# Value projection in the split form of q and k, with 128 output rows, in a six-layer attention and feed-forward kernel

## The edit

x is transposed with an identity and a shift matrix that are 192 columns wide, in which the first sequence's columns come again behind the second's; so 64 to 191 are the two sequences in swapped order. The plain copy of the transposed x (xsT) is gone; the split parts are 192 columns wide. The weights of the values are split too, in a second pair of GpSimd operations. The values are computed by six fp32r matmuls of 128 output rows: the first head of each pair with the sequences in order, the second with them swapped. Scores and the product with the values follow this layout. TensorE waits for the second part of the split ahead of the layer's first value projection. Four constant loads are added.

```diff
-        wqk_hi = sb("wqk_hi", [P, 2 * INNER], fp32r)
-        wqk_lo = sb("wqk_lo", [P, 2 * INNER], fp32r)
+        wqkv_hi = sb("wqkv_hi", [P, 3 * INNER], fp32r)
+        wqkv_lo = sb("wqkv_lo", [P, 3 * INNER], fp32r)
...
+            for wide, c in ((identw, c_ident), (shiftw, c_shift)):
+                load(wide[:, 0:P], c)
+                load(wide[:, P:XW], c[:, 0:SEQ])
...
-                pool.tensor_copy(wqk_hi[:, :], wcur[:, C_QKV:C_QKV + 2 * INNER]).then_inc(S("w_hi"), 1)
-                hold(pool, S("w_hi"), l + 1)
-                pool.tensor_tensor(wqk_lo[:, :], wcur[:, C_QKV:C_QKV + 2 * INNER], wqk_hi[:, :].bitcast(fp32),
-                                   ALU.subtract).then_inc(S("w_split"), 1)
+                for n in range(2):
+                    part = slice(2 * INNER * n, 2 * INNER + INNER * n)
+                    pool.tensor_copy(wqkv_hi[:, part], wcur[:, part]).then_inc(S("w_hi"), 1)
+                    hold(pool, S("w_hi"), 2 * l + n + 1)
+                    pool.tensor_tensor(wqkv_lo[:, part], wcur[:, part], wqkv_hi[:, part].bitcast(fp32),
+                                       ALU.subtract).then_inc(S("w_split"), 1)
...
-                act.activation(xs_hi[:, par, :], TB[:, 0, 0:P], ACT.Copy).then_inc(S("a_xhi"), 1)
-                act.activation(xsT[:, par, :], TB[:, 0, 0:P], ACT.Copy).then_inc(S("a_xsT"), 1)
+                act.activation(xs_hi[:, par, :], TB[:, 0, 0:XW], ACT.Copy).then_inc(S("a_xhi"), 1)
...
-                mm(TB[0:64, 0, 0:P], xc[:, 0:64], ident[:, :])
-                mm(TB[64:128, 0, 0:P], xc[:, 64:128], shift[:, :]).then_inc(S("a_xT"), 1)
+                mm(TB[0:64, 0, 0:XW], xc[:, 0:64], identw[:, :])
+                mm(TB[64:128, 0, 0:XW], xc[:, 64:128], shiftw[:, :]).then_inc(S("a_xT"), 1)
...
-                            m = mm(SB_[64 * b:64 * b + 64, h, SEQ * r:SEQ * r + SEQ],
+                            m = mm(SB_[64 * b:64 * b + 64, h ^ b, SEQ * r:SEQ * r + SEQ],
...
-                w = wcur[:, c:c + HH * DH].rearrange("p (r h d) -> p r h d", h=2, d=DH)
                 for h in range(2):
-                    for b in range(2):
-                        m = mm(TB[64 * h:64 * h + 64, 1, PAIRS * DH * b:PAIRS * DH * (b + 1)],
-                               xsT[:, par, 64 * b:64 * b + 64], w[:, :, h, :])
+                    dst = TB[:, 1, PAIRS * DH * h:PAIRS * DH * (h + 1)]
+                    seqs = slice(SEQ * h, SEQ * h + P)
+                    mm(dst, xs_hi[:, par, seqs], w_hi[:, :, h, :], start=h == 0, stop=False)
+                    mm(dst, xs_hi[:, par, seqs], w_lo[:, :, h, :], start=False, stop=False)
+                    m = mm(dst, xs_lo[:, par, seqs], w_hi[:, :, h, :], start=False)
...
-                                   probT[64 * h:64 * h + 64, r, 64 * b:64 * b + 64],
-                                   v[64 * h:64 * h + 64, b, r, :])
+                                   probT[64 * s_:64 * s_ + 64, r, 64 * b:64 * b + 64],
+                                   v[64 * s_:64 * s_ + 64, h, r, :])
...
-                pe.wait_ge(S("w_split"), l + 1)
+                pe.wait_ge(S("w_split"), 2 * l + 1)
...
+                pe.wait_ge(S("w_split"), 2 * l + 2)
                 values(0, 0)
...
                 dve.wait_ge(S("a_xhi"), l * TILES + t + 1)
-                dve.wait_ge(S("a_xsT"), l * TILES + t + 1)
-                dve.tensor_tensor(xs_lo[:, par, :], TB[:, 0, 0:P], xs_hi[:, par, :].bitcast(fp32), ALU.subtract).then_inc(S("a_xlo"), 1)
+                dve.tensor_tensor(xs_lo[:, par, :], TB[:, 0, 0:XW], xs_hi[:, par, :].bitcast(fp32), ALU.subtract).then_inc(S("a_xlo"), 1)
```

More of the change, by code:

```diff
@@ L15 @@
 UNITS = 2 * TILES
+XW = P + SEQ
 XH, XD = 16, DM // 16
@@ L61, in gated_flamingo_kernel @@
         shift = sb("shift", [P, P])
+        identw = sb("identw", [P, XW])
+        shiftw = sb("shiftw", [P, XW])
         causal = sb("causal", [P, SEQ])
@@ L139, in gated_flamingo_kernel @@
         xc = sb("xc", [P, DM])
-        xsT = sb("xsT", [P, 2, P])
-        xs_hi = sb("xs_hi", [P, 2, P], fp32r)
-        xs_lo = sb("xs_lo", [P, 2, P], fp32r)
+        xs_hi = sb("xs_hi", [P, 2, XW], fp32r)
+        xs_lo = sb("xs_lo", [P, 2, XW], fp32r)
         sq = sb("sq", [P, 2, HH, DH])
@@ L171, in gated_flamingo_kernel @@
         ATTN_DMAS, MLP_DMAS = 8, 12
-        CONST_DMAS = 19
+        CONST_DMAS = 23
         def vec(a):
@@ L469, in evac_v @@
                 act.wait_ge(S("a_v"), n)
-                act.activation(v[:, :, :, 0:DH], TB[:, 1, :].rearrange("p (b r d) -> p b r d", b=2, d=DH), ACT.Copy).then_inc(S("a_vs"), 1)
+                act.activation(v[:, :, :, 0:DH], TB[:, 1, :].rearrange("p (h r d) -> p h r d", h=2, d=DH), ACT.Copy).then_inc(S("a_vs"), 1)
             def step(l, i, k):
@@ L648, in project @@
                 for n, done in enumerate(("a_q", "a_k")):
-                    mm(dst[:, n, :], xs_hi[:, par, :], part(wqk_hi, n), stop=False)
-                    mm(dst[:, n, :], xs_hi[:, par, :], part(wqk_lo, n), start=False, stop=False)
+                    mm(dst[:, n, :], xs_hi[:, par, 0:P], part(wqkv_hi, n), stop=False)
+                    mm(dst[:, n, :], xs_hi[:, par, 0:P], part(wqkv_lo, n), start=False, stop=False)
                     if n == 0:
                         pe.wait_ge(S("a_xlo"), l * TILES + t + 1)
-                    mm(dst[:, n, :], xs_lo[:, par, :], part(wqk_hi, n), start=False).then_inc(S(done), 1)
+                    mm(dst[:, n, :], xs_lo[:, par, 0:P], part(wqkv_hi, n), start=False).then_inc(S(done), 1)
             def transpose_qk(n):
@@ L682, in values @@
             def values(par, half):
-                c = C_QKV + 2 * INNER + HH * DH * half
-                w = wcur[:, c:c + HH * DH].rearrange("p (r h d) -> p r h d", h=2, d=DH)
+                c = 2 * INNER + HH * DH * half
+                w_hi, w_lo = (w[:, c:c + HH * DH].rearrange("p (r h d) -> p r h d", h=2, d=DH) for w in (wqkv_hi, wqkv_lo))
                 for h in range(2):
-                    for b in range(2):
-                        m = mm(TB[64 * h:64 * h + 64, 1, PAIRS * DH * b:PAIRS * DH * (b + 1)],
-                               xsT[:, par, 64 * b:64 * b + 64], w[:, :, h, :])
+                    dst = TB[:, 1, PAIRS * DH * h:PAIRS * DH * (h + 1)]
[3 more added lines that the diff above has]
+                    m = mm(dst, xs_lo[:, par, seqs], w_hi[:, :, h, :], start=False)
                 m.then_inc(S("a_v"), 1)
@@ L705, in step @@
                 for r in range(PAIRS):
-                    for h in range(2):
+                    for s_ in range(2):
                         for b in range(2):
+                            h = s_ ^ b
                             m = mm(RB[64 * b:64 * b + 64, h, (DH + 1) * r:(DH + 1) * (r + 1)],
-                                   probT[64 * h:64 * h + 64, r, 64 * b:64 * b + 64],
-                                   v[64 * h:64 * h + 64, b, r, :])
+                                   probT[64 * s_:64 * s_ + 64, r, 64 * b:64 * b + 64],
+                                   v[64 * s_:64 * s_ + 64, h, r, :])
                 m.then_inc(S("a_pv"), 1)
```

## What the kernel has to compute

```python
def attn_layer(x, Wqkv, qs, ksc, Wo):          # x: 64 x 64 x 128, shifted by one token in its second half
    qkv = x @ Wqkv                             # Wqkv: 128 x 3072
    q, k, v = jnp.split(qkv, 3, -1)            # 16 heads of 64 each
    q = l2norm(q) * qs;  k = l2norm(k) * ksc   # then the rotary tables
    out = local_attention(q, k, v)             # per head: softmax(q k^T) v under a local causal mask
    return out @ Wo

for i in range(6):
    x = attn_layer(shift_tokens(x), Wqkv[i], q_scale[i], k_scale[i], Wo[i]) + x
    x = ffn_layer(shift_tokens(x), ln_g[i], ln_b[i], W1[i], b1[i], W2[i], b2[i]) + x
```

## Where the time went without the edit

| | |
|---|---|
| time, median of 3 (lowest to highest) | 4205.27 us (4204.09 to 4209.42) |
| profiled execution: span | 4200.2 us |
| busy: TensorE matmul, VectorE, GpSimd, ScalarE | 84%, 88%, 66%, 49% |
| chain that ended last: PE, DVE, ACT, issue | 43%, 39%, 8%, 8% |
| VectorE busy in 600 to 900 us (inside attention) | 293.37 of 300 us |
| TensorE busy in 600 to 900 us | 257.92 of 300 us |
| value projection, matmuls of 256 columns, fp32 | 3,072 records, 424.1 us busy, 1.10 us per unit |
| six fp32r matmuls of q and k of one unit, first start to last end (708.29 to 709.94 us) | 1.65 us |
| weight split of q and k, conversion | 6 times, 1.90 us each |
| one VectorE operation of 512 PSUM columns | 0.69 us |
| two units, from one long qk multiplication to the next (699.85 to 716.66 us) | 16.81 us |

### Profiler output for the unedited kernel

How to read it: one execution, slowest core, us unless ns; L and a number is a source line. 1 busy time by engine, 2 the same in 40 slices (tenths; PEclk the granted TensorE clock), 3 DMA queues, 4 the chain that set the end, 5 groups by cost and what they waited for, 6 DMA issues and landing times.

```text
span 4200.2 us, 119659 instructions
## 1 busy us (share of the span) xinstructions
PE 3507.7 (84%) x47140; PEld 2710.5 (65%) x47140; DVE 3685.1 (88%) x5726; ACT 2046.5 (49%) x3558; POOL 2771.0 (66%) x1669
## 2 busy tenths in 40 slices
PE   4776888888888888888888888888888888888888
PEld 3555666666666666666666666666666666666666
DVE  5887999976999976999986999985999995999994
ACT  2333555543555543555553555553555553555553
POOL 2334777754777754777764777763777773777771
PEclk8887999999999999999999999999999999999999
DMA  1000000000000000000000000000000000000000
GB/s 36 7 27 7 0 0 0 0 22 6 0 0 0 0 22 6 0 0 0 0 16 12 0 0 0 0 0 27 0 0 0 0 0 27 1 0 0 0 0 20
DMA packets 41120, 25.02 MB, mean 6 GB/s; under 512 B 17996, under 2 KB 39504, under 8 KB 40272
## 3 DMA queue, kind: packets, MB, share of 16 engines
q1 hardware_dynamic: 41040, 23.80, 2.0%
HBM read 21.69 MB, written 2.10 MB: 6 GB/s over the span
## 4 chain that ended last, share of the span: by engine, by line
PE 43%; DVE 39%; ACT 8%; issue 8%; DVEq 1%; POOL 0%; SPq 0%; DMA 0%; POOLq 0%; ACTq 0%
PE banks L539 31%; DVE qk L1003 14%; DVE ssq L986 5%; ACT qkT L466 5%; PE banks L661 4%; DVE t L978 4%; DVE o L1034 3%; PE banks L720 3%; DVE t L989 3%; DVE t L988 3%; PE banks L697 2%; ACT xs_hi L447 1%; PE banks L593 1%; DVE x_l L893 1%; DVE xf L1010 1%
## 5 line engine op out<-in xcount | busy, mean ns | idle before, releaser
L354 POOL TENSOR_TENSOR rinv<-rinv,neghalf 128x16 f32<-128x16 f32 x384 | 1123.3, 2925 | 31.9
L360 POOL TENSOR_TENSOR t<-t 128x1024 f32<-128x1024 f32 x372 | 1056.5, 2840 | 0.0
L1003 DVE TENSOR_TENSOR qk<-t,rinv 128x1024 f32<-128x1024 f32 x384 | 848.4, 2209 | 0.0
L470 ACT ACTIVATE v<-banks 128x512 f32<-128x512 f32 x384 | 229.4, 597 | 835.1 <-PE banks L539 835.1
L352 POOL TENSOR_SCALAR rinv<-ssq 128x16 f32<-128x16 f32 x384 | 95.9, 250 | 706.0 <-DVE ssq L986 706.0
L661 PE MATMUL banks<-ident,qk 128*128 128x128 f32 x3072 | 414.1, 278 | 162.6 <-DVE qk L1003 162.6
L978 DVE TENSOR_TENSOR t<-banks,tab 128x512 f32<-128x512 f32 x768 | 495.6, 687 | 50.7 <-ACT sq L454 9.3
L466 ACT ACTIVATE qkT<-banks 128x1024 f32<-128x1024 f32 x384 | 393.1, 1024 | 300.5 <-PE banks L661 300.5
L661 PEld LDWEIGHTS banks<-ident,qk 128*128 128x128 f32 x3072 | 342.7, 142 | 208.8 <-DVE qk L1003 208.8
L986 DVE TENSOR_REDUCE ssq<-sq 128x16 f32<-128x1024 f32 x384 | 465.6, 1213 | 0.0
L539 PEld LDWEIGHTS banks<-wcur,oT 128*128 128x128 f32 x3072 | 404.4, 193 | 54.0 <-ACT oT L482 22.6
(11 more groups left out here) (128 smaller groups left out, 7293.7 us busy)
## 6 DMA issues: line engine op xcount, KB each, us to landing
wcur<-in_L_ffn_Wqkv_dram SPq DMA_DIRECT2D x6, 1536.0 KB, 6.3
wcur<-in_L_ffn_Wo_dram SPq DMA_DIRECT2D x6, 512.0 KB, 7.3
xr<-in_x_dram SPq DMA_DIRECT2D x4, 512.0 KB, 5.8
ctxs<-in_ctx_dram SPq DMA_DIRECT2D x32, 64.0 KB, 1.8
out_dram<-xr SPq DMA_DIRECT2D x8, 256.0 KB, 2.4
wcur<-in_L_ffn_W_dram SPq DMA_DIRECT2D x6, 341.0 KB
wcur<-in_L_ffn_W_dram SPq DMA_DIRECT2D x6, 128.0 KB
wcur<-in_L_ffn_b_dram SPq DMA_DIRECT2D x30, 0.5 KB
```

Of the source, the lines that this page charges most:

```text
L354: pool.tensor_tensor(rinv[:, k, :, :], rinv[:, k, :, :], neghalf[:, :].rearrange("p (a b) -> p a b", a=2), ALU.pow).then_inc(S("a_rinv"), 1)
L360: pool.tensor_tensor(t1[:, k, :, :, :], t1[:, k, :, :, :], t2[:, k, :, :, :], ALU.add).then_inc(S("a_sum"), 1)
L470: act.activation(v[:, :, :, 0:DH], TB[:, 1, :].rearrange("p (b r d) -> p b r d", b=2, d=DH), ACT.Copy).then_inc(S("a_vs"), 1)
L1003: dve.tensor_tensor(qk[:, :, :, :], t1[:, k, :, :, :], rinv[:, k, :, :].unsqueeze(3).to_broadcast([P, 2, HH, DH]), ALU.mult).then_inc(S("a ...
```

## On the chip

The kernel needs nearly the same time, 0.18% more.

The changed kernel takes 4212.69 us (median of 20 runs, 4207.69 to 4217.42) beside 4204.92 us for the kernel before (20 runs, 4201.45 to 4210.22). The ratio is 1.0018, with a 95% interval of 1.0011 to 1.0024: slower by 0.18%. The forecast was 4210 us, no change or slightly slower.

A forecast was written before the change was run, and what follows sets the result against it. The prediction took VectorE and its handover with GpSimd to bound attention. Value-weight splits of 3.4 and 1 us plus loads of 1 us, less about 1 us, gave plus 4.5 us: 4210 us, range 4198 to 4232.

The forecast's parts named there:

- Nothing in the steady part: Attention's repeated units: neither TensorE's shorter value projection nor ScalarE's dropped copy was counted, and VectorE's longer subtraction was expected to vanish.
- TensorE's gain in the value projection: Attention units: value projection falls from 1.10 us to about 0.85 to 1.0 us; counted as nothing, TensorE idles for VectorE.
- VectorE's wider subtraction: Ahead of the multiplication into qk: 128 to 192 columns, about 0.07 us per two units, expected hidden; unhidden 13 us.
- The handover of VectorE and GpSimd: Attention: their large SBUF operations never seem to run together, and this handover decides the length of two units.
- the near 4600 us: Odd units: multiplication loses its 0.15 us lead, lasts 3.29 us, up to 2 us in 192 pairs; slower overall 0.34.
- The split at the layer starts: GpSimd ahead of the first tile copy: 3.4 us in the first layer, 1 us together in the other five.
- The four loads: Constant loads added by the change: may cost 1 us.
- an earlier split of x at the layer starts: Layer starts: x is split earlier, a gain of about 1 us taken off the sum.

## Afterwards

### Why the prediction held, and which of its terms were off

**The main cause.** The change costs 7.8 us, mostly because GpSimd splits the value weights ahead of the first tile copy of each layer, and because four more constant loads lie ahead of the first work. The first layer's copy comes 3.69 us later behind the first part of the split. With the split moved behind the first two copies the ratio to the kernel before fell from 1.0018 to 1.0010, 3.4 us; with the four loads moved behind the others as well it fell to 1.0004, another 2.5 us. That the two together are most of the cost is shown: 0.0014 of the ratio went with them, and an estimate of this difference's interval from those of the two ratios is 0.0011 to each side. The 1.7 us left can't be told from nothing (interval 0.9995 to 1.0013). Each of the two steps is only of the size of its own interval, so what each cause is worth rests on the traces: 3.69 us at the first layer, about 0.13 us at each of five others, and 1.8 us at the start of the kernel.

The forecast of 4210 us, within 0.2% of the kernel before, was met by 4212.69 us, 0.18% above it. It was near the edge: the interval of the ratio, 1.0011 to 1.0024, reaches beyond 0.2%.

**Nothing in the steady part: right, with one cost not counted.** The prediction said that TensorE's gain in the value projection and VectorE's wider subtraction both vanish there. Two units take 16.814 us, 16.818 us before. The projection did become shorter (0.98 us per unit instead of 1.09 us, forecast 0.85 to 1.0 us). The prediction let this gain vanish because TensorE waits for VectorE in every second unit. The trace shows that there was hardly a gain to lose: the transposes of x, now 192 columns wide, take back much of it (about 30 us in the whole kernel, of about 42 us), and TensorE is busy for 257.70 us of 300 us inside attention, 257.92 us before. The subtraction did become longer (0.35 us instead of 0.29 us), but the multiplication behind it waits anyway for GpSimd's addition.

**The handover of VectorE and GpSimd: right, and shown by adding to it.** The prediction said that VectorE's multiplication into qk and GpSimd's addition of two product tensors don't run together, and that the one that comes second waits for the other. An operation of 0.35 us more on VectorE ahead of the waiting multiplication left the period at 16.81 us and shortened the multiplication from 3.35 to 3.08 us. The same operation in the other unit, where the multiplication has a lead of only 0.15 us, made it 3.34 us long in place of 1.22 us and the period 19.19 us; the kernel took 4640.59 us (one run). This is the near 4600 us that the prediction named as a rare way to slower; the change left the lead at 0.15 us and so did not meet it.

The Trainium skill, in "SBUF — State Buffer", section "SBUF: two separate sides", describes the port pair that VectorE and GpSimd share as an exclusive lock: an operation of VectorE with two inputs in SBUF and one of GpSimd that reads SBUF don't share it, and the one that starts first has it for the whole instruction. By that rule the trace agrees: 0.05 us decided between 3.40 us and 1.21 us for the same multiplication, and GpSimd's addition was 3.42 us long where it came second and 2.37 us where it came first. The wait is a little less than a full one: the second multiplication ended 1.08 us after the addition, and takes 1.21 us alone.

**The split at the layer starts: right in kind.** The prediction let the split of the value weights delay the first tile copy by 3.4 us in the first layer and by 1 us in the other five together. The trace has 3.69 us, as the conversion of 1,024 columns took 1.23 us and not half of 1.88 us, and about 0.6 us, as GpSimd's wait of 3.32 us for the residual did absorb nearly all.

**The terms that were mis-sized.** The sum was 3.4 + 1 + 1 - 1 = 4.4 us, which the prediction gave as 4.5 us, and 7.8 us were measured. The four loads were put at 1 us and measured 1.8 us by the start of the first VectorE operation (2.5 us by the ratios): each added load takes its own issue, 0.48 us apart in the queue, and the first work waits for the last of the constant loads, which stand behind them. The queue of the changed kernel:

```profile
8.24 0.43 SPq L211 DMA_DIRECT2D shift<-in_c_shift_dram  x1
8.72 0.91 SPq L211 DMA_DIRECT2D identw<-in_c_ident_dram  x2
9.66 0.91 SPq L211 DMA_DIRECT2D shiftw<-in_c_shift_dram  x2
10.62 0.43 SPq L211 DMA_DIRECT2D causal<-in_c_causal_dram  x1
```

The other term was wrong in its sign. The prediction took off 1 us for an earlier split of x at the layer starts. VectorE's subtraction, the split's second half, does start earlier with respect to the first transpose of x in five of the six layers (0.95 us behind it instead of 1.03 us), but the first matmul of the projection doesn't wait for it. It waits for ScalarE's copy of the transposed x, and transposes and copy are now 192 columns wide: the projection starts 0.97 us behind the first transpose instead of 0.81 us. In the first layer, at a granted clock of 0.67 (0.65 before), it is 1.34 us instead of 1.07 us. From the first transpose to the first inverse norm it is 0.27 us more in the first layer (6.95 instead of 6.68 us). Where TensorE's granted clock is 1.00 it is 0.06 us more: 5.31 us in the kernel with the split moved, 5.25 us in the kernel before. An estimate from these two differences is a cost of about 0.6 us over six layers, not a gain of 1 us. With it the traces add up to 3.5 us (the first layer's transposes behind the split), 0.6 us (the other five copies), 1.8 us (the loads) and 0.6 us, 6.5 us of the 7.8 us.

In the profiled executions the layer starts differ by more. From a layer's first copy to the start of its first inverse norm's power the layers after the first take 7.71 us on average, 7.14 us before, and most of that goes with TensorE's granted clock. In the 8 us from the first copy of the second layer, kernel before and then changed kernel (us, PE busy, granted clock as a share of 2.4 GHz, DMA share, GB/s):

```profile
1002.94:1010.94 8.00, 5.05 (x24) 1.00 0.30 68
```

```profile
1010.56:1018.56 8.00, 5.82 (x20) 0.79 0.29 68
```

Before, two of five such layer starts kept the clock at 1.00, after it none did; the others have 0.79, between the two levels of 2.4 and 1.2 GHz. Ahead of each of them TensorE waits for the feed-forward's last residual and the first copy. The traces don't tie this to the change: where the split was added alone, with TensorE's work unchanged, none of the five kept 1.00 either (7.58 us on average), while with the extra operation in the even units, and TensorE's work as in the changed kernel, four of five did (6.73 us). With the split moved, and with split and loads moved, one of five did (7.85 and 7.87 us). As each kernel has one profile, it stays open whether the change makes the full clock rarer there.

The two profiled spans differ by 13.0 us and the medians by 7.8 us. Of the 13.0 us, 6.4 us lie ahead of the first layer's first copy, 2.9 us between the layers' first copies and first inverse norms, and 4.3 us behind the layers' last copies, in the feed-forward and the next split; the steady part took 0.8 us less. The stretch from the first VectorE operation to the first layer's weight split, in which all kernels have the same work, took between 337.4 and 340.1 us in the profiles of the seven kernels. Single profiles can therefore place a delay such as the copy's, but can't divide the last few microseconds.

### What to carry to other kernels

Take an engine's work off a path only after asking who waits for it, and count what the new form adds on the same engine: here the shorter value projection was bought with wider transposes of x, and TensorE was busy for as long as before. Two small costs ahead of the first work of a stage were paid almost in full. Work that is needed later than the first step belongs behind that step in its engine's order, and constants that are needed late belong on a semaphore of their own. Where VectorE and GpSimd both have long SBUF operations, read from the timeline who begins first and by how much; a lead of 0.15 us was worth 2.4 us per pair of units here.

### What the runs showed of the hardware that was not expected

- The handover has its own steps of 2 us. One multiplication of 128 x 1024 took 1.21 us with a lead of 0.05 us over GpSimd's addition and 3.40 us with a lag of 0.05 us; an extra operation of 0.35 us on VectorE added nothing to the period in one unit and 2.38 us in the next.
- With two more GpSimd instructions ahead of its loop, GpSimd took up its work about 0.08 us later in every even unit (idle 0.77 us instead of 0.68 us, median of the third layer), and the whole pair became 0.077 us longer: between the sum of squares and the addition, a delay on this engine was paid in full. The cause of the 0.08 us is open.
- At the full granted clock, six fp32r matmuls of 256 columns with 128 output rows took 0.98 us, and four fp32 matmuls of 256 columns with 64 output rows, which overlap in pairs, 1.09 us.
